# Second expert FFN: from every expert over every row to rows sorted by expert

### Which function is being tuned?

```python
x: (1250, 512)
...
# FFN 2: T = 512 rows, top 2 of 8 experts, indices and weights are inputs; w1 (8, 512, 256), w2 (8, 256, 512)
flat_ids = expert_indices.reshape(-1)
order = jnp.argsort(flat_ids)
bin_ids = flat_ids[order]
token_ids = order // 2
xg = x_flat[token_ids]                      # 1024 rows
y = jnp.zeros_like(xg)
for e in range(8):
    h = jax.nn.gelu(xg @ w1[e], approximate=False)
    y = jnp.where((bin_ids == e)[:, None], h @ w2[e], y)
w = expert_weights.reshape(-1)[order][:, None]
out = jnp.zeros((T, hs), x.dtype).at[token_ids].add(w * y)
x = x + out
```

### Which lines change?

Once per run, the 1024 (row, expert) pairs are ranked by expert into at most 15 tiles of 128 (`second_counts`, `second_pairs`); this is done on VectorE and TensorE in the middle of FFN 1's third tile in order. GpSimd scatters the pairs' numbers and weights to DRAM after FFN 1's fifth tile, and the normalised rows in the output stage. All experts' weights are loaded ahead: 8 x 512 KB in the edge stage and 8 x 512 KB in the output stage; they are split in the output stage and stay in SBUF. FFN 2 takes one sorted tile after another, reads the weights at a register's offset, and adds each tile's weighted result to one of two DRAM arrays in turn; the two arrays are read back, summed and stored.

```diff
+T2 = (2 * T1 - E1) // NP + E1
+IN_LOADS = range(4, 4 + 9 * E1, 9)
...
+SPLITS = [x for u in range(NT + 1) for x in ([("in", u)] if u < E1 else []) + ([("out", u - 3)] if u >= 3 else [])]
...
 # VectorE, FFN 1
+                    if i == FT - 1:
+                        second_counts()
                     for b in range(HB):
                         hidden(i, b)
+                        if i == FT - 1 and b == 0:
+                            second_pairs()
...
+            def low_second(n):
+                kind, e = SPLITS[n]
+                high, low = (w[:, e * 1024:(e + 1) * 1024] for w in halves_2[kind])
+                v.wait_ge(a_w, n + 1)
+                v.tensor_tensor(out=low, in0=low.bitcast(F32), in1=high.bitcast(F32), op=ALU.subtract).then_inc(v_w, 1)
...
 # TensorE, FFN 1
+                if i == FT - 1:
+                    pe.wait_ge(v_pairs, 3)
                 down_of(i, 0)
...
 # TensorE, FFN 2
-            for e in range(E1):
-                pe.wait_ge(v_w1, e + 1)
-                for h in range(2):
...
-                    for k in range(4):
-                        for a, b in PASSES:
-                            mm = pe.matmul(out=banks[2 + h][:, :], lhsT=a1_hl[:, a, k, h * 128:(h + 1) * 128],
-                                           rhs=x_hl[:, b, k], start=k + a + b == 0, stop=k == 3 and a == 1)
...
+            def turn_rows_2(j):
+                pe.wait_ge(d_rows_2[j % 4], 16 * (j // 4 + 1))
...
+                for k in range(4):
+                    tr = pe.transpose(out=banks[6 + j % 2][:, k * 128:(k + 1) * 128], in_=x_2[j % 4][:, k * 128:(k + 1) * 128],
+                                      identity=ident)
...
+            def up_2(j):
...
+                for k in range(4):
+                    for a, b in PASSES:
+                        mm = pe.matmul(out=banks[j % 2][:, 0:256], lhsT=xT_2[j % 2][:, a, k * 128:(k + 1) * 128],
+                                       rhs=halves_2["in"][b][:, bass.DynSlice(expert_2[j] + k * 256, 256)],
+                                       start=k + a + b == 0, stop=k == 3 and a == 1)
...
+            def down_2(j):
...
+                for k in range(2):
+                    for a, b in PASSES:
+                        mm = pe.matmul(out=banks[4 + j % 2][:, :], lhsT=hT_2[j % 2][:, a, k * 128:(k + 1) * 128],
+                                       rhs=halves_2["out"][b][:, bass.DynSlice(expert_2[j] + k * 512, 512)],
+                                       start=k + a + b == 0, stop=k == 1 and a == 1)
...
 # GpSimd, output stage and FFN 2
+                if t >= NT - T5:
+                    b = t - (NT - T5)
+                    g.wait_ge(v_norm, NT // 2 + b + 1)
+                    for k in range(2):
+                        g.indirect_dma_start(out=second_rows, out_offset=bass.IndirectOffsetOnAxis(
+                            ap=pair_i[k][:, b:b + 1], axis=0), in_=ln[:, b], in_offset=None).then_inc(d_pair, 16)
+            for j in range(T2):
+                g.wait_ge(a_y, FT + j + 1)
...
+                else:
+                    g.wait_ge(*odd_or_even(j - 2))
+                g.indirect_dma_start(out=acc_odd if j % 2 else acc, out_offset=bass.IndirectOffsetOnAxis(
+                    ap=meta_sb[:, j, 0:1].bitcast(I32), axis=0), in_=y_2[j % 4], in_offset=None,
+                    bounds_check=N + TILE - 1, oob_is_err=True, compute_op=ALU.add).then_inc(odd_or_even(j)[0], 16)
...
 # DMA queue of SyncE, after the last tile
+            for t in range(T5):
+                if t == 0:
+                    s.wait_ge(*odd_or_even(T2 - 2))
+                s.dma_start(out=total_2[1][:, t], in_=acc_odd[t * NP:(t + 1) * NP]).then_inc(d_x[t], 16)
+            s.wait_ge(*odd_or_even(T2 - 1))
+            for t in range(T5):
+                s.dma_start(out=total_2[0][:, t], in_=acc[t * NP:(t + 1) * NP]).then_inc(d_x[t], 16)
+            for t in range(T5):
+                s.wait_ge(v_total, t + 1)
+                s.dma_start(out=out[t * NP:(t + 1) * NP], in_=total_2[0][:, t]).then_inc(d_store, 16)
```

More of the change, by code:

```diff
@@ L167, in dram, with phase_tensors @@
             return nc.dram_tensor(name, shape, dt, kind="Internal").ap()
+        def phase_tensors(**sizes):
+            with ExitStack() as phase:
+                return [phase.enter_context(nc.sbuf_tensor(n, [128, words], dt))[:, :]
+                        for n, (words, dt) in sizes.items()]
+        before_ln = sum(CONSTS.values()) + ALIGN + NT * D
+        before_turned = before_ln + NT * ROW
+        before_zone = before_turned + 4 * NPAD + max(EJ, NREC) * REC
+        _, in_high, out_high, second_h = phase_tensors(
+            zone_gap=(before_zone, F32), second_in_high=(E1 * 1024, F32R), second_out_high=(E1 * 1024, F32R),
+            second_hidden_hl=(1024, F32R))
+        _, out_low, extra = phase_tensors(turned_gap=(before_turned, F32), second_out_low=(E1 * 1024, F32R),
+                                          extra_hl=(1024, F32R))
+        _, second_x = phase_tensors(ln_gap=(before_ln, F32), second_rows_hl=(2048, F32R))
         arena = ctx.enter_context(nc.sbuf_tensor("arena", [128, ARENA], F32))
@@ L279, in program @@
         half_cmp = pair_tmp(2 * SHARED * E0).rearrange("p (h e) -> p h e", e=E0)
-        n_t, end_t, base_t, tmp_t = small(2 * E0), small(2 * E0), small(2 * E0), small(2 * E0)
+        kinds = small(8 * E0)
+        n_t, end_t, base_t, tmp_t = (kinds[:, i * 2 * E0:(i + 1) * 2 * E0] for i in range(4))
         limit_t, shift_t, te_half = small(E0), small(E0), small(2 * SHARED)
@@ L285, in program @@
         te_row, te_new = (small(NTE).bitcast(I32) for _ in range(2))
+        second_te = small(T2).bitcast(I32)
         wz = zone_of(zone, ZONE)
@@ L354, in program @@
-        co = sz(E1 * T5).rearrange("p (e t) -> p e t", e=E1)
-        cw = sz(2 * T5).rearrange("p (t k) -> p t k", k=2)
+        assert before_zone == zone and before_turned == lnT_at and before_ln == ln_at
+        in_low, hot_first, hot_rest, wo_sb = phase_tensors(
+            second_in_low=(E1 * 1024, F32R), extra_hot_first=(2 * NP, F32R), extra_hot_rest=(8 * NP, F32R), w_out=(512, F32))
+        extra_hl = [extra[:, h * 512:(h + 1) * 512] for h in range(2)]
+        hot_first = hot_first.rearrange("p (t n) -> p t n", t=2)
@@ L930, in hidden, with second_counts @@
                                 op=ALU.mult).then_inc(v_hid, 1)
+            def second_counts():
+                e_of, w_of = (a.rearrange("p (t k) -> p t k", k=2) for a in (ei_sb, ew_sb))
+                eid = K["node"][:, 0:E1].unsqueeze(1).to_broadcast([128, T5, E1])
+                v.wait_ge(d_ew, 32)
+                T.wait()
+                T.did(v.tensor_copy(out=ei_sb, in_=ei_sb.bitcast(I32)))
+                T.wait()
+                T.did(v.tensor_tensor(out=twice, in0=e_of[:, :, 0], in1=e_of[:, :, 1], op=ALU.is_equal))
+                T.wait()
+                T.did(v.tensor_tensor(out=tmp_2, in0=twice, in1=w_of[:, :, 1], op=ALU.mult))
+                T.wait()
+                T.did(v.tensor_tensor(out=w_of[:, :, 0], in0=w_of[:, :, 0], in1=tmp_2, op=ALU.add))
+                T.wait()
+                T.did(v.scalar_tensor_tensor(out=e_of[:, :, 1], in0=twice, scalar=float(E1), in1=e_of[:, :, 1],
+                                             op0=ALU.mult, op1=ALU.add))
+                for k, pick in enumerate((pick_a, pick_b)):
+                    T.wait()
+                    T.did(v.tensor_tensor(out=pick, in0=eid, in1=e_of[:, :, k].unsqueeze(2).to_broadcast([128, T5, E1]),
+                                          op=ALU.is_equal))
+                T.wait()
+                T.did(v.tensor_tensor(out=both_2, in0=pick_a, in1=pick_b, op=ALU.add))
+                T.wait()
+                T.did(v.tensor_copy(out=far_2[:, 0], in_=both_2[:, 0]))
+                for t in range(1, T5):
+                    T.wait()
+                    T.did(v.tensor_tensor(out=far_2[:, t], in0=far_2[:, t - 1], in1=both_2[:, t], op=ALU.add),
+                          *((v_count, 1) if t == T5 - 1 else ()))
@@ new lines, in second_pairs @@
+            def second_pairs():
+                v.wait_ge(p_before, 3)
+                v.wait_ge(*pair_scatters(0))
+                T.wait()
+                whole(banks[7][:, 64:64 + E1], 1, NP, NP.bit_length() - 1, end_2, base_2, n_2, int_2)
+                T.wait()
+                T.did(v.tensor_tensor(out=rank_2, in0=banks[7][:, 0:T5 * E1].rearrange("p (t e) -> p t e", e=E1),
+                                      in1=base_2.unsqueeze(1).to_broadcast([128, T5, E1]), op=ALU.add))
+                spare_2 = cmp_2[:, 0:T5]
+                for k, pick in enumerate((pick_a, pick_b)):
+                    T.wait()
+                    T.did(v.tensor_tensor(out=spare_2, in0=rank_2, in1=pick, op=ALU.mult))
+                    T.wait()
+                    T.did(v.tensor_reduce(out=tmp_2, in_=spare_2, op=ALU.add, axis=AX.X))
+                    if k:
+                        T.wait()
```

(85 more changed lines are left out.)

298 lines of the change are left out of this document (158 added, 140 removed).

### What did one profiled run look like?

The page is one execution under the profiler, slowest core; times in us unless marked ns, Lnnn a source line. Parts: engine busy times, 40 slices in busy tenths (PEclk is TensorE's granted clock), DMA queues, the critical chain, the costliest instruction groups (busy, mean ns, idle before and its releaser), DMA issues.

```text
span 1434.6 us, 24478 instructions
## 1 busy us (share of the span) xinstructions
PE 1350.9 (94%) x8774; PEld 831.1 (58%) x8774; DVE 1150.8 (80%) x1459; ACT 1002.8 (70%) x2000; POOL 919.1 (64%) x762
## 2 busy tenths in 40 slices
PE   4947999999899999999999699999999999998999
PEld 3534746887278874888567544444434443336887
DVE  7888837998189973999469769999999999994665
ACT  6337737887178863888467459999999999984433
POOL 4226675888787888878883467777777777762000
PEclk9959999999999999999999889999999999999999
DMA  9429467268727666765623769999999999994421
GB/s 342 155 96 330 127 235 250 66 243 305 268 40 276 210 224 200 256 237 158 181 45 67 223 198 304 306 305 302 306 305 304 307 309 298 287 307 161 142 89 59
DMA packets 91601, 316.54 MB, mean 221 GB/s; under 512 B 23754, under 2 KB 25988, under 8 KB 80859
## 3 DMA queue, kind: packets, MB, share of 16 engines
q1 hardware_dynamic: 45832, 202.57, 37.8%
q0 software_dynamic: 45648, 112.41, 28.6%
HBM read 378.96 MB, written 77.16 MB: 318 GB/s over the span
## 4 chain that ended last, share of the span: by engine, by line
PE 79%; DVE 11%; DMA 5%; issue 2%; POOL 2%; ACT 1%; SPq 0%; DVEq 0%; ACTq 0%; POOLq 0%
PE pair L1599 32%; PE pair L1741 10%; PE pair L1761 6%; PE pair L1636 5%; PE pair L1758 5%; PE pair L1855 3%; PE pair L1866 3%; PE pair L1653 3%; PE pair L1703 3%; DMA arena<-node_table,arena 2%; PE pair L1590 2%; POOL arena L1953 2%; DVE arena L1048 2%; PE pair L1807 1%; PE pair L1696 1%
## 5 line engine op out<-in xcount | busy, mean ns | idle before, releaser
L1916 POOL DMA_INDIRECT sorted_edges<-arena x311 | 457.6, 1471 | 105.3 <-issue 98.1
L910 DVE TENSOR_TENSOR weights_hl<-arena,weights_hl 128x1024 fp32r<-128x1024 f32 x342 | 405.4, 1222 | 63.2 <-ACT weights_hl L1242 60.4
L1953 POOL DMA_INDIRECT arena<-node_table,arena x352 | 341.1, 969 | 128.3 <-issue 89.2
L1242 ACT ACTIVATE weights_hl<-arena 128x1024 fp32r<-128x1024 f32 x342 | 351.9, 1060 | 47.6 <-PE pair L1599 47.4
L1599 PE MATMUL pair<-weights_hl,rows_hl 128*128 128x512 f32 x1368 | 327.8, 397 | 4.6 <-DVE rows_hl L915 1.7
L1048 DVE TENSOR_TENSOR arena<-pair,arena 128x1536 f32<-128x1536 f32 x176 | 307.3, 1746 | 0.0
L1599 PEld LDWEIGHTS pair<-weights_hl,rows_hl 128*128 128x128 f32 x1368 | 253.2, 189 | 70.6 <-DVE weights_hl L910 10.6
L1741 PE MATMUL pair<-arena 64*128 64x512 f32 x704 | 185.1, 634 | 4.8 <-DVE arena L1048 4.8
L1599 PE MATMUL pair<-weights_hl,hidden_hl 128*128 128x512 f32 x684 | 165.6, 395 | 0.0
L1391 ACT ACTIVATE arena<-arena 128x32 f32<-128x32 bf16 x704 | 157.8, 313 | 0.0
L1045 DVE TENSOR_TENSOR arena<-pair,arena 128x512 f32<-128x512 f32 x176 | 120.4, 684 | 28.6 <-PE pair L1741 21.3
(11 more groups left out here) (292 smaller groups left out, 1534.4 us busy)
## 6 DMA issues: line engine op xcount, KB each, us to landing
arena<-in_w SPq DMA_DIRECT2D x73, 2048.0 KB, 8.5
arena<-in_w SPq DMA_DIRECT2D x85, 1024.0 KB, 9.5
sums<-arena SPq DMA_DIRECT2D x88, 512.0 KB, 5.6
other_down<-in_w SPq DMA_DIRECT2D x8, 1024.0 KB, 11.7
arena<-in_v SPq DMA_DIRECT2D x16, 512.0 KB, 4.4
pair_rows<-arena SPq DMA_DIRECT2D x1, 5934.0 KB, 26.3
arena<-pair_rows SPq DMA_DIRECT2D x23, 256.0 KB, 3.8
arena<-node_table,arena POOLq DMA_INDIRECT x352, 5.0
```

Source lines behind the costliest of these rows:

```text
L910: v.tensor_tensor(out=part[s][:, 1], in0=by_chunk(n)[4], in1=part[s][:, 0].bitcast(F32), op=ALU.subtract).then_inc(v_low, 1)
L1242: a.activation(out=part[s][:, 0], in_=cols, func=ACT.Copy).then_inc(a_high, 1)
L1916: g.indirect_dma_start(out=sorted_edges, out_offset=bass.IndirectOffsetOnAxis(ap=slot_i[:, j:j + 1], axis=0), in_=er[:, j, :], in_offset=N ...
L1953: g.indirect_dma_start(out=row, out_offset=None, in_=table, in_offset=bass.IndirectOffsetOnAxis(ap=senders[:, i:i + 1], axis=0)).then_inc( ...
```

### How fast was the old version?

| what | value |
|---|---|
| median of 3 runs | 1435.24 us |
| the profiled execution: own time, span of its trace | 1436.6 us, 1434.6 us |
| mean granted TensorE clock | 0.973 |
| PE, DVE, ACT, POOL busy, share of the span | 94%, 80%, 70%, 64% |
| edge stage, 1180 to 1200 us: PE busy, DVE busy, DMA share, rate | 19.52 us, 19.20 us, 0.93, 304 GB/s |
| output stage, 1300 to 1320 us: PE, DVE, ACT busy, DMA share | 18.52 us, 6.69 us, 6.11 us, 0.51 |
| output stage, 1320 to 1340 us: PE, DVE, ACT busy, DMA share | 18.64 us, 13.55 us, 10.68 us, 0.40 |
| FFN 2, 1380 to 1400 us: PE, DVE, ACT busy, DMA share | 20.00 us, 12.07 us, 8.63 us, 0.32 |
| load of FFN 2 weights, 512 KB: issue to landing, median | 4.4 us |
| load of 256 KB of sorted rows in FFN 1: issue to landing, median | 3.8 us |

### What happened to the run time?

The edit cost 0.82% of the run time.

After the change the kernel takes 1446.97 us (median of 10 runs, 1441.57 to 1453.4), beside 1435.99 us before (10 runs, 1430.29 to 1440.57). The ratio is 1.0082, 95% interval 1.0058 to 1.0107. The profiled execution spans 1446.1 us at a mean granted clock of 0.962.

What follows compares the result with a forecast made beforehand. TensorE bounded FFN 2 before; afterwards DRAM adds would, at 3.9 us a tile. FFN 2 at 78 us against 90.6 us gains 12 us, earlier stages pay 17 us: 5 us slower, 1440 us, between 1419 and 1464.

Steps and rivals of the forecast that it cites:

- the gain in FFN 2: FFN 2 to the end: 78 us against 90.6 us before, 12 us gained.
- The costs: Output stage 8 us, edge stage 4 us and ranking in FFN 1 5 us, 17 us in the sum.
- A sorted tile costs 3.4 us of TensorE time if products of 256 columns cost half of those of 512: FFN 2 on TensorE: 12 x 0.114 + 6 x 0.227 + 6 x 0.11 = 3.4 us a tile.
- The adds in DRAM set the pace, 3.9 us a tile: FFN 2: each add waits for the one two tiles back; at least 3.3 us, taken as 3.9 us a tile.
- the 6.5 us of the forecast: FFN 2: the time an add into DRAM takes to land, giving at least 3.3 us a tile.
- the 0.6 us added for issue and handshakes: FFN 2: allowance on top of the adds' 3.3 us a tile, giving 3.9 us.
- Seven us to the first result: Start of FFN 2: 7 us until its first result, before 14 x 3.9 = 55 us for the rest.
- Reading back, summing and storing: 10 us, after a last add of 6.5 us: End of FFN 2: 6.5 us for the last add to land, then about 10 us to read back, sum and store.
- The output stage pays 8 us for the splits and the DMA: Output stage: fourteen more splits (VectorE 17 us, ScalarE 15 us), 4 MB of weights and scattered rows, partly hidden: 8 us more.
- 4 MB of weights cost the edge stage 4 us: Edge stage at DMA share 0.93: 4 MB more, 14 us at 304 GB/s if nothing hides it, taken as 4 us.
- The ranking costs FFN 1 5 us of small operations on VectorE: FFN 1: some 40 small dependent VectorE operations while TensorE waits, about 5 us.

### Why was the prediction right, and what it did not see?

The forecast was 1440 us, slower by about 5 us, within 1419 to 1464 us. The measured time is 1446.97 us against 1435.99 us before, a ratio of 1.0082 (1.0058 to 1.0107), slower by 11 us. The direction was right: the gain in FFN 2 is real but smaller than what the stages ahead of it pay. That the total came so near is in part luck. The costs were put 10 us too low (17 us against 27.3 us) and the gain 6 us too low (12 us against 17.7 us), and the two errors work against each other.

The main cause: FFN 2 became 17.7 us shorter (90.6 to 72.9 us), and what prepares it made the earlier stages longer by 27.3 us (29.2 us with 1.9 us at the very start, which a kernel without the sorted FFN 2 shows too). With four of the preparing costs taken away together (fifteen register loads cut to one, no scatter of the pairs' numbers, the sums gathered ahead of the scattered rows, no weight loads in the edge stage) the kernel took 1433.99 us, 0.9982 (0.9968 to 0.9997) of the kernel before. It leaves out work that the result needs, so it shows what the costs are worth and is no version to use. Part of the longer stages is the clock: ahead of FFN 2, TensorE was at the lower of its two levels for 92 us, beside 79 us before and 72 us with the four costs away.

- **A sorted tile costs 3.4 us of TensorE time if products of 256 columns cost half of those of 512.** Right: 12 products of 256 columns took 1.42 us, six of 512 columns 1.39 us, the turns 0.66 us, together 3.47 us, and reading the weights at a register's offset added nothing that shows.
- **The adds in DRAM set the pace, 3.9 us a tile.** Wrong, and the term behind the missed gain. TensorE sets the pace: the adds followed each other every 3.47 us, each after a wait for the tile's result. An add landed in 4.7 to 4.8 us (median), and the next one to the same array went out 0.8 us after a landing when it had to wait, so the adds alone could have gone at some 2.8 us a tile. Only the last tile waited, 1.4 us. Even the 6.5 us of the forecast made 3.3 us a tile, less than TensorE's 3.4 us; the 0.6 us added for issue and handshakes tipped it. The 6.5 us was also the median of more than adds: FFN 1's adds alone landed in 6.1 us. From the first add to the last there were 46.5 us, not 55 us.
- **Seven us to the first result.** Too low: the first add went out 12.0 us after FFN 2's first work on TensorE. A turn and the first products took 3.8 us there where they take 1.9 us otherwise, as the granted clock stood at 0.50 from 1374.4 to 1377.8 us. The rest is order: the second products of the first tile began at 1382.3 us, behind the first products of three tiles.
- **Reading back, summing and storing: 10 us, after a last add of 6.5 us.** Right for the first: from the landing of the last add at 1436.1 us to the end there are 10.0 us. The add itself took 4.4 us. With 12.0, 46.5, 4.4 and 10.0 us FFN 2 took 72.9 us and not 78 us.
- **The output stage pays 8 us for the splits and the DMA.** The size was near (5.9 us, and up to 11 us in other profiles of the same order), the mechanism only in part. One wait came from the order on GpSimd, which stood 10.4 us for the normalised rows with the gathers of the sums behind them; TensorE then waited 3.3 us for the sums. With those gathers put first the wait was gone and the stage took 46.6 us instead of 50.1 us. The other wait, 3.3 us for ScalarE and through it for VectorE's statistics (1.4 us before), is put down to the splits, which stand between these steps on both engines. That is read from the order of the instructions; no run took the splits away.
- **4 MB of weights cost the edge stage 4 us.** Right: these loads added alone to the kernel before cost 4.6 us (ratio 1.0032, 1.0013 to 1.0051). The stage ran at a DMA share of 0.91 without them, and VectorE's waits for gathers grew from 3.2 to 9.2 us with them. In the one profile after the change the stage is 6.2 us longer; executions differ there by some microseconds.
- **The ranking costs FFN 1 5 us of small operations on VectorE.** The size was near for that place (4.1 us), the mechanism was off: TensorE waited 3.0 us for a weight load behind a fill of 1920 writes of 8 bytes on the same queue. With the fill issued twice the loss there grew to 11.2 us.
- **Not in the sum: GpSimd's scatters of the pairs' numbers, 4.0 us.** Eight scatters at 304 to 317 us put GpSimd 15 us behind TensorE. It caught up to 10.7 us and fell back to 15.2 us, and 330 us after the scatters ScalarE needed a buffer whose add had not landed and waited 3.3 us. Without the eight scatters GpSimd was 9.3 us behind at that place, the wait was gone and the kernel took 1440.77 us. What puts GpSimd 9.3 us behind without them is open.
- **Not in the sum: fifteen register loads on TensorE, 6.0 us.** They stand between FFN 1 and the turning of the nodes and follow each other every 0.83 us, so that TensorE stood idle for 10.8 us. With one load the change-over was 39.2 us instead of 45.2 us (39.4 us before); over all profiles the difference is 3 to 6 us. The Trainium skill, page "DMA: Bandwidth & Descriptors", section "Latency and other measured facts", gives a floor of about 600 ns for such a load (`tensor_load`). The trace agrees only if the register operations behind each load are counted in (0.83 us from one to the next); the load's own record is 0.31 us (median), below that floor, and the measurement decides.

The last two terms, 10 us together in this profile, are more than the 6 us by which the forecast fell short; the larger gain in FFN 2 made up for part of them.

There is a second-order effect in the change-over. Because the nodes were turned late, seven VectorE operations on four columns fell into the time of GpSimd's copies (821.7 to 826.2 us), and four of them took 0.69 to 0.71 us. With one register load in place of fifteen they ended before the copies and took 0.16 to 0.18 us. With zeros written by GpSimd for 6.95 us in that place, one such operation took 7.57 us. The Trainium skill, page "SBUF — State Buffer", section "Who interferes with whom", says that the two engines share a pair of ports that one holds for a whole instruction while the other blocks; the trace agrees, with 7.57 us beside a write of 6.95 us.

### What carries over to other kernels?

A change that shortens the last stage by preparing it earlier has to be priced where the preparation runs, engine by engine, also for what looks free: register loads on the busiest engine's queue, small scatters on an engine that is always a few microseconds from being needed, tiny writes ahead of large loads in one queue. An engine can be pushed behind at one point and be waited for hundreds of microseconds later, so lay the two traces over each other and look for the jumps, instead of looking only at the place of the edit. On an in-order queue, work that waits for a late input belongs behind work that others already wait for.

### What did the runs show of the hardware that was not expected?

- Register loads from SBUF on TensorE's sequencer followed each other every 0.83 us; fifteen in a row left TensorE without a product for 10.8 us.
- A DMA of 15 KB as 1920 writes of 8 bytes cost the loads behind it several microseconds: the next load landed in 3.6 us without it, in 9.0 us with it and in 14.5 us with two of them. Issued twice, TensorE fell back by 11.2 us instead of 4.1 us. The Trainium skill, page "DMA: Bandwidth & Descriptors", section "Why small descriptors are slow (HBM only)", names a fixed overhead for each packet; the trace agrees in direction, with 5.5 us more to the landing for the second 1920 writes.
- Adds into DRAM of 128 rows by indirect DMA landed in 4.7 to 4.8 us in FFN 2, where 112 GB/s were moved, and in 6.1 us in FFN 1 of the kernel before, at 188 GB/s (medians).
- While GpSimd wrote zeros to SBUF for 6.95 us, a VectorE operation on 128 x 4 numbers took 7.57 us instead of 0.17 us.
- During waits of TensorE of 2 to 11 us, or just behind them, the granted clock fell to 0.50 for stretches of 3.4 to 10.3 us. A wait of 7.7 us in FFN 1, for instance, cost TensorE some 2.4 us more by the clock.
- A product of 256 columns took 0.118 us with its weights loaded under the one before, half of one of 512 columns (0.227 us).
